# Graph messages and a mixture of experts on one core: six groups of nodes instead of five, dispatched in steps

## The edit

The 49 windows are split 6, 10, 10, 9, 8, 6 instead of 12, 11, 10, 9, 7. With a padding for 8 experts in each group this makes 19, 27, 27, 25, 23 and 19 expert tiles, 140 in all, where there were 31, 29, 27, 25 and 21, 133 in all. The expert tiles begin in slots 25, 42, 62, 80, 95 and 108 instead of 33, 52, 72, 90 and 103, and the last window is combined in slot 123 instead of 119. In slots 97, 98 and 99 there are no expert tiles. The dispatch of a group is spread over slots, two windows in each, and starts in slots 26, 36, 56, 74, 90 and 101 (before, all of a group in slot 31, 50, 70, 88 or 101). The ring falls back to seven places at pack 12 instead of 24. The expert weights W1 are loaded two tiles ahead instead of one, and the node rows for the combining one window ahead.

```diff
--- before.py
+++ after.py
@@ -1,3 +1,4 @@
+import math
 from contextlib import ExitStack
 
 import concourse.bass as bass
@@ -22,14 +23,16 @@
 UN = COLS // 2
 PERM = 7
 EXTRA = 5
-EARLY = 24
+EARLY = 12
 SPILL = (20, 21, 22, 23)
 NS = 12
 NREC, NLOCKB, NX, NXG, NXO, NXR, NW1 = 8, 4, 4, 16, 3, 4, 3
-GROUPS = (12, 11, 10, 9, 7)
-SCATTER_LAGS = (8, 5, 5, 5, 4)
-FFN_LAG = 2
-FFN_RATES = (2, 2, 2, 3, 3)
+GROUPS = (6, 10, 10, 9, 8, 6)
+SCATTER_LAGS = (15, 5, 5, 5, 5, 4)
+SCATTER_RUN = 2
+BEGIN_LAGS = (14, 11, 11, 11, 10, 6)
+FFN_RATES = (2, 2, 2, 2, 2.5, 3)
+QUIET = 3
 COMBINE_LAG = 3
 
 
@@ -89,13 +92,16 @@
     begin_at, done_at, slot = [], [], 0
     steps = {}
     for g in range(len(GROUPS)):
-        slot = max(slot, last_pack[g] + SCATTER_LAGS[g] + FFN_LAG)
+        slot = max(slot, last_pack[g] + BEGIN_LAGS[g])
         begin_at.append(slot)
-        left = list(range(tiles_of[g] + 2))
-        while left:
-            take = FFN_RATES[g]
-            steps[slot] = [(g, j) for j in left[:take]]
-            left = left[take:]
+        first, j = slot, 0
+        while j < tiles_of[g] + 2:
+            if PACKS - 1 <= slot < PACKS - 1 + QUIET:
+                first += 1
+            else:
+                upto = min(math.floor((slot - first + 1) * FFN_RATES[g]), tiles_of[g] + 2)
+                steps[slot] = [(g, k) for k in range(j, upto)]
+                j = upto
             slot += 1
         done_at.append(slot - 1)
     combine_at, at = [], 0
@@ -107,7 +113,10 @@
     combine_in = {}
     for w in range(WINDOWS):
         combine_in.setdefault(combine_at[w], []).append(w)
-    scatter_in = {last_pack[g] + SCATTER_LAGS[g]: g for g in range(len(GROUPS))}
+    scatter_in = {}
+    for w in range(WINDOWS):
+        g = group_of[w]
+        scatter_in.setdefault(last_pack[g] + SCATTER_LAGS[g] + (w - starts[g]) // SCATTER_RUN, []).append(w)
 
     spill_dram = nc.dram_tensor("put_by", (len(SPILL) * P, PSIZE), F32).ap()
     h_dram = nc.dram_tensor("h_rows", (WINDOWS * P, HROW), F32).ap()
@@ -452,14 +461,14 @@
                                          bass.IndirectOffsetOnAxis(ap=rec_o[:, 0:1].bitcast(I32), axis=0)
                                          ).then_inc(over_got, 16)
 
-                def scatter(g_):
-                    pool.wait_ge(rows_ready, g_ + 1)
-                    for w in range(starts[g_], ends[g_]):
-                        rows = rows_of(w)
-                        for k in range(2):
-                            g.indirect_dma_start(xs_dram[g_],
-                                                 bass.IndirectOffsetOnAxis(ap=pos_i[0:rows, k, w:w + 1], axis=0),
-                                                 xg[0:rows, w % NXG, :], None).then_inc(sent[g_ % 2], 16)
+                def scatter(w):
+                    g_, rows = group_of[w], rows_of(w)
+                    if w == starts[g_]:
+                        pool.wait_ge(rows_ready, g_ + 1)
+                    for k in range(2):
+                        g.indirect_dma_start(xs_dram[g_],
+                                             bass.IndirectOffsetOnAxis(ap=pos_i[0:rows, k, w:w + 1], axis=0),
+                                             xg[0:rows, w % NXG, :], None).then_inc(sent[g_ % 2], 16)
 
                 def gather_outputs(w):
                     g_ = group_of[w]
@@ -492,10 +501,10 @@
                         rounds = pool.value_load(over_rounds[0:1, 0:1], min_val=1, max_val=OVF_MAX)
                         with pool.Fori(0, rounds) as r:
                             gather_over(r + 1, False)
-                    if i in scatter_in:
-                        if scatter_in[i] == 0:
+                    for w in scatter_in.get(i, ()):
+                        if w == 0:
                             pool.wait_ge(zeroed, 16 * len(GROUPS))
-                        scatter(scatter_in[i])
+                        scatter(w)
                     for w in combine_in.get(i, ()):
                         gather_outputs(w)
 
@@ -634,6 +643,7 @@
                     for j in range(3):
                         load_rows(g, j)
                     load_w1(g, 0)
+                    load_w1(g, 1)
 
                 def store_y(g, j):
                     n = first_tile[g] + j
@@ -648,6 +658,7 @@
                                  ).then_inc(reloaded[n], 16)
 
                 def load_x2(w):
+                    sp.wait_ge(x2_out[w % NX], 16 * (w // NX + 1))
                     if w >= NXO:
                         sp.wait_ge(out_out[w % NXO], 16 * (w // NXO))
                     sp.dma_start(xo[:, w % NXO, :], x2_dram[w * P:(w + 1) * P, :]).then_inc(xo_in[w % NXO], 16)
@@ -669,15 +680,17 @@
                             sp.dma_start(x2_dram[(w - 1) * P:w * P, :], xw[:, (w - 1) % NX, :]
                                          ).then_inc(x2_out[(w - 1) % NX], 16)
                     for w in combine_in.get(i, ()):
-                        sp.wait_ge(x2_out[w % NX], 16 * (w // NX + 1))
-                        load_x2(w)
+                        if w == 0:
+                            load_x2(0)
+                        if w + 1 < WINDOWS:
+                            load_x2(w + 1)
                     for g, j in steps.get(i, ()):
                         if j == 0:
                             begin(g)
                         if j + 3 < tiles_of[g]:
                             load_rows(g, j + 3)
-                        if j + 1 < tiles_of[g]:
-                            load_w1(g, j + 1)
+                        if j + 2 < tiles_of[g]:
+                            load_w1(g, j + 2)
                         if j >= 2:
                             store_y(g, j - 2)
                     for w in combine_in.get(i, ()):
```

## What the kernel has to compute

```python
def _L0_gnn_ref(x, edge_index, edge_weight, node_lock, W, b):
    ...
    W_eff = jnp.where(norm_all_in > 1e-08, W_pruned, W)
    h = x @ W_eff.T
    src, dst = (edge_index[0], edge_index[1])
    locked = jnp.zeros((n,), dtype=bool).at[node_lock].set(True)
    lock = locked[dst] | (src == dst)
    msg = edge_weight[:, None] * h[src]
    norm_feat_msg = jnp.linalg.norm(msg, axis=1)
    norm_all_msg = jnp.sum(norm_feat_msg) / msg.shape[0]
    mask0 = (norm_feat_msg < THR_A * norm_all_msg) & ~lock
    msg = jnp.where(mask0[:, None], 0.0, msg)
    out = jax.ops.segment_sum(msg, dst, num_segments=n) + b
    return out

def _L0_ffn_ref(x, gamma, beta, Wr, br, W1, b1, W2, b2):
    ...
    logits = jnp.einsum('bsd,de->bse', xn, Wr) + br
    top_vals, top_idx = jax.lax.top_k(logits, K)
    w = jax.nn.softmax(top_vals, axis=-1)
    ...
    for e in range(E):
        h = jax.nn.gelu(jnp.einsum('bsd,dh->bsh', xn, W1[e]) + b1[e], approximate=False)
        y_e = jnp.einsum('bsh,hd->bsd', h, W2[e]) + b2[e]
        y = y + y_e * w_full[..., e, None]
    return y

x = x + _L0_gnn_ref(_layernorm(x, axis=-1), edge_index, edge_weight, L0_gnn_node_lock, L0_gnn_W, L0_gnn_b)
x = x + _L0_ffn_ref(_layernorm(x, axis=-1)[None], L0_ffn_gamma, ...)[0]
```

## Baseline

| | before |
|---|---|
| time, median of 3 runs | 1699.03 us (1698.3 to 1700.09) |
| profiled execution, own time | 1702.28 us |
| profiled execution, span | 1700.3 us |
| TensorE matmul busy | 1240.4 us (73%) |
| GpSimd busy | 1100.6 us (65%) |
| VectorE busy | 930.8 us (55%) |
| ScalarE busy | 712.6 us (42%) |
| gathers of h, instructions and mean into the ring | x792, 976 ns |
| mean rate of all DMA | 197 GB/s |

### Profiler output for the unedited kernel

One profiled execution on the slowest core, in us unless ns is written; L12 is line 12 of the kernel. 1 busy time (PEld: TensorE's weight loads), 2 busy tenths in 40 slices (PEclk: granted clock), 3 DMA queues, 4 the chain that ended last, 5 costly groups with the idle time before them and its releaser, 6 DMA issues.

```text
span 1700.3 us, 24698 instructions
## 1 busy us (share of the span) xinstructions
PE 1240.4 (73%) x6776; PEld 1065.8 (63%) x6776; DVE 930.8 (55%) x2945; ACT 712.6 (42%) x1890; POOL 1100.6 (65%) x1123
## 2 busy tenths in 40 slices
PE   5797776776763699987498888368988569980891
PEld 2576665665653588876377777257877458870790
DVE  7779996666662455554355555345555444532331
ACT  5640003555542556654355564335554435530220
POOL 5227777777777777756777777777777777305103
PEclk9985556788877799999699999679998879995896
DMA  9355974474473678764578784368886468632763
GB/s 324 129 149 170 362 250 129 126 242 126 131 219 119 189 237 249 240 196 132 171 240 257 239 260 140 124 201 244 258 255 184 131 198 274 214 120 86 228 225 97
DMA packets 208178, 334.39 MB, mean 197 GB/s; under 512 B 37500, under 2 KB 137667, under 8 KB 206635
## 3 DMA queue, kind: packets, MB, share of 16 engines
q1 hardware_dynamic: 147883, 183.22, 32.4%
q0 software_dynamic: 52608, 142.00, 29.5%
q10 hardware_dynamic: 7552, 7.60, 1.4%
HBM read 259.10 MB, written 79.99 MB: 199 GB/s over the span
## 4 chain that ended last, share of the span: by engine, by line
PE 30%; DVE 20%; POOL 19%; ACT 12%; issue 12%; DMA 6%; ACTq 1%; SPq 1%; DVEq 0%; POOLq 0%
POOL ring L426 11%; PE ps L770 9%; PE ps L832 8%; ACT keep L922 7%; PE ps L819 7%; POOL slot_inputs L460 5%; DVE work L1154 4%; DVE work L1150 3%; PE ps L724 3%; DMA ring<-h_rows,recs 3%; ACT L947 2%; DMA big<-in_L_ffn_W_dram 1%; DVE work L1147 1%; POOL work L474 1%; DVE S L1222 1%
## 5 line engine op out<-in xcount | busy, mean ns | idle before, releaser
L426 POOL DMA_INDIRECT ring<-h_rows,recs x792 | 772.6, 976 | 241.3 <-issue 233.7
L922 ACT ACTIVATE keep<-lockb,coef 128x128 f32<-128x128 f32 x882 | 349.9, 480 | 327.8 <-DVE coef L1215 327.8
L770 PE MATMUL ps<-ring,S 128*128 128x256 f32 x1584 | 400.2, 412 | 42.8 <-DVE S L1222 42.8
L770 PEld LDWEIGHTS ps<-ring,S 128*128 128x128 f32 x1584 | 325.0, 208 | 97.4 <-DVE S L1222 45.9
L1222 DVE SCALAR_TENSOR_TENSOR S<-iota_row,coef,keep 128x128 f32<-128x128 f32 x882 | 295.6, 352 | 86.9 <-ACT keep L922 59.1
L819 PE MATMUL ps<-work,big 128*128 128x128 f32 x2128 | 274.7, 285 | 4.2 <-DMA big<-in_L_ffn_W_dram 3.1
L832 PE MATMUL ps<-big,work 128*128 x1064 | 256.4, 384 | 24.1 <-ACT work L947 22.3
L819 PEld LDWEIGHTS ps<-work,big 128*128 128x128 f32 x2128 | 263.2, 201 | 6.4 <-DMA big<-in_L_ffn_W_dram 4.6
L832 PEld LDWEIGHTS ps<-big,work 128*128 128x128 f32 x1064 | 193.7, 192 | 50.6 <-issue 29.5
L1324 DVE TENSOR_TENSOR work<-ps,b_b 128x256 f32<-128x256 f32 x133 | 56.4, 424 | 295.8 <-PE ps L832 293.1
L947 ACT ACTIVATE work<-ps,param_cols 128x128 f32<-128x128 f32 x532 | 149.2, 370 | 154.2 <-PE ps L819 153.1
(11 more groups left out here) (208 smaller groups left out, 1160.6 us busy)
## 6 DMA issues: line engine op xcount, KB each, us to landing
big<-in_L_ffn_W_dram SPq DMA_DIRECT2D x133, 512.0 KB, 5.1
big<-slot_inputs SPq DMA_DIRECT2D x133, 128.0 KB, 4.0
slot_outputs<-work SPq DMA_DIRECT2D x133, 128.0 KB
ring<-h_rows,recs POOLq DMA_INDIRECT x792, 3.7
h_rows<-ring SPq DMA_DIRECT2D x7, 899.5 KB, 5.3
xw<-x_rows SPq DMA_DIRECT2D x49, 128.0 KB, 4.1
x_rows<-xw SPq DMA_DIRECT2D x49, 128.0 KB, 4.0
work<-x_rows SPq DMA_DIRECT2D x49, 128.0 KB, 3.0
```

What stands on the lines that cost most here:

```text
L426: g.indirect_dma_start(places[q][:, u, :], None, h_dram, bass.IndirectOffsetOnAxis(ap=idx[:, half * UN + u, 0:1], axis=0)).then_inc(gather ...
L770: pe.matmul(ps[:, w % 2, 0:D], S[:, t % NS, :], places[place_of[i]][:, u, 0:D], start=(c == 0), stop=(c == COLS - 1)).then_inc(messages_up, 1)
L922: act.activation(keep[:, i % 2, u, :], lockb[:, w % NLOCKB, :], ACT.Identity, scale=coef[:, i % 2, 5, u:u + 1], bias=coef[:, i % 2, 4, u:u ...
```

## Timing with the edit

The kernel needs nearly the same time, 0.35% more.

| | before | after |
|---|---|---|
| time, median of 5 runs | 1700.09 us (1698.3 to 1701.75) | 1706.65 us (1703.06 to 1708.38) |
| ratio, 95% interval | | 1.0035 [1.0022, 1.0048] |
| profiled execution, span | 1700.3 us | 1701.3 us |
| last gather issued | 1461.7 us | 1477.8 us |
| messages of pack 97 done | 1500.8 us | 1498.7 us |

The change made the kernel slower by 0.35%. The profiled execution of the changed kernel is the fastest of its five (1703.06 us), that of the kernel before, with 1702.28 us, lies above all five timed ones, so the two traces differ by only 1.0 us; they show how that small difference comes about, but not each microsecond of the 6.6 between the medians.

The account below looks back on a forecast made before the run. The prediction took GpSimd's gather issuing and, beside two expert tiles a pack, TensorE as alternating limits; 11 us gained up to pack 97 and 19 us lost behind it gave about 1707 us, range 1678 to 1730.

Parts of the forecast that it names:

- the second dispatch: Second group's dispatch: GpSimd there at about 580 us, row numbers at about 618 us, a stop of nearly 40 us.
- The last gather: GpSimd's last gather, put at 1470 to 1480 us, with about 6 transfers (7.5 us) fewer to issue up to pack 97.
- First term that was off: End of pack 97's messages, put at about 1490 us against 1501 us before.
- Second term that was off: Behind pack 97, before the next expert tiles: 34 us for routing.
- The other terms of that part: Behind pack 97: 73 us fifth group's tiles, 8 us to start the sixth, 71 us its tiles, 32 us combining.
- the gain up to pack 97: From the start to the end of pack 97's messages: 11 us gained.
- the loss behind it: From pack 97's end to the kernel's end: 218 us against 199 us, 19 us lost.
- The weights two tiles ahead: Expert tiles behind pack 97: the earlier weight loading was taken as included in the tile pace, without its own size.
- The rival of the prediction: Second dispatch: GpSimd's stop hardly comes, last gather near 1440 us, kernel about 1675 us; chance of any faster result 0.34.

## Looking back

### Why the prediction was right, and where two of its terms were not

The forecast was about 1707 us, 8 us slower; measured were 1706.65 us against 1700.09 us.

**The main cause.** GpSimd issues all indirect transfers (a mean of 976 ns each and 0.30 us between two), and what it has not gathered TensorE cannot sum. In the changed kernel it stops for 30.3 us and 11.7 us at the dispatch of the second and third group, against 17.3 us and 2.1 us before, and its last gather comes 16.1 us later. That uses up what the change wins behind it: TensorE needs 20.9 us instead of 39.1 us from the last gather to the end of pack 97, the last pack, which therefore ends only 2.1 us earlier. Behind pack 97 the change fills the wait of 37.4 us for the last group's rows, but puts 12 tiles more there, and loses 3.1 us. With dispatch and combining of the early groups put some slots later, and nothing else touched, the two stops are gone and the kernel takes 1664.2 us, 2.1% less than the kernel before; the last gather and the end of pack 97 both come 40.4 us earlier than in the changed kernel. So the stops are what turned a schedule that reaches 1664.2 us into a loss of 0.35%.

Not all of those 2.1% are the merit of the six groups. The kernel before has stops of its own (21.7 us ahead of its last gather, 19.4 us of them at the same two dispatches), and what it would gain without them was not run. Pack 97 ends 42.5 us earlier in the run without stops than in the kernel before; by the traces about 17 us of that are such stops (21.7 against 4.3 us), about 7.5 us are six transfers fewer ahead of the last gather, and 18.2 us are the shorter way from there to the end of pack 97.

**Why GpSimd stops there.** GpSimd needs about 11.3 us to gather a pack (nine transfers of 0.95 us with 0.30 us between two); beside two tiles a pack takes TensorE 12.9 us. During a stretch of tiles GpSimd therefore runs ahead, and it is packs ahead of VectorE's program order when it comes to a dispatch whose row numbers VectorE computes in its own slot. The prediction read this from the 17.3 us stop of the kernel before and put GpSimd at the second dispatch at about 580 us and the row numbers at about 618 us; the trace shows 581.7 us (612.0 less the wait of 30.3) and 612.0 us. The dispatch is not the only place: with it alone moved three slots on, GpSimd stopped 38.0 us at the first group's combining, and the kernel took 1711.3 us.

**The last gather.** Predicted 1470 to 1480 us, measured 1477.8 us. In the traces it comes about so: six transfers fewer ahead of it (6 x 1.25 = 7.5 us), stops of 47.1 us instead of 21.7 us (those over 2 us, 5.1 us of them a place in the ring at 419 us), and a start 2.0 us earlier: -7.5 + 25.4 - 2.0 = 15.9 us, against 16.1 us measured. The prediction had one stop of nearly 40 us in it, at the second dispatch. That stop was 30.3 us, since the row numbers came 6 us sooner than put and GpSimd 2 us later; the 11.7 us at the third dispatch and the 5.1 us for a place in the ring were not in it at all. So the mechanism was right, but that its sum met the last gather was in part luck.

**First term that was off: the end of pack 97.** It was put at about 1490 us and came at 1498.7 us. The prediction let TensorE follow the last gather by 10 to 20 us, but two of the fifth group's slots of tiles stand between the last packs, and it followed by 20.9 us (before: 39.1 us, beside three tiles a pack). The gain up to there was 2.1 us instead of 11 us.

**Second term that was off: the routing of the sixth group.** The prediction charged 34 us from pack 97 to the next tile. It took 12.9 us (1498.7 to 1511.6 us): the first tile had no wait for its rows, the schedule has no tiles in slots 97 to 99 that VectorE would have to work ahead of the routing, and TensorE's waits in those 12.9 us are 4.0, 0.5 and 3.7 us, for ScalarE's and VectorE's steps of the routing. The other terms of that part were 78.0 us for the fifth group's tiles, 3.2 us to start the sixth, 77.6 us for its tiles and 30.9 us of combining, for the predicted 73, 8, 71 and 32. Its sum was 202.6 us, not 218 us, a loss of 3.1 us against the 199.5 us before, not 19 us.

**So the size was right partly by luck.** Gain and loss were both put too high, the gain up to pack 97 by 9 us and the loss behind it by 16 us, and these cancel in part. The traces differ by 1.0 us, not by the 8 us of the sum; the medians differ by 6.6 us, since the profiled execution of the kernel before was 2.2 us above its median and that of the changed kernel 3.6 us below. So that the sum comes within a microsecond of the measured median is luck. That the expected gain is eaten at GpSimd is shown by the run without stops; that the loss is 0.35% rather than nothing is not explained by the traces to the microsecond.

**More tiles.** Beside the packs no cost of them showed: with six unused tiles taken out of the second and fourth group the kernel did not get faster but took 1716.0 us. That schedule also combines earlier, which put four more transfers ahead of GpSimd's last gathers and moved the last one 10.8 us back. Behind pack 97 tiles cost nearly their full time: with six taken out of the last two groups the kernel took 1685.5 us, 21.2 us less by the medians, or 3.5 us a tile. The change has 38 tiles there instead of 26, which at 3.74 us is 45 us, and that is what it pays for the removed wait of 37.4 us.

**The weights two tiles ahead** were counted in the pace but not sized. With W1 loaded one tile ahead the changed kernel takes 1715.4 us, so the second tile is worth about 9 us; without it the rest of the change would have lost about 15 us.

**The rival of the prediction** said that if GpSimd's stop hardly came, the last gather would fall near 1440 us and the kernel end at about 1675 us. The stop came, 30.3 us long. The run that took the stops away, by a later dispatch and combining and not by earlier tiles, bears out its price: 1437.4 us and 1664.2 us.

### What to carry to other kernels

Find the engine whose stops are never made up; here it looks only 65% busy, less than TensorE, in part because the 0.30 us between its transfers is not counted: where it issues without a stop it shows 76 us of 100. Then ask of every wait in its program order how far ahead of the others it will be when it comes there: a schedule that gives other engines more to do lets the issuing engine run further ahead, into a dispatch or a combining whose data are not ready. Move all such points together: here moving the dispatch alone handed the stop to the combining, and only both together removed it. And look for such stops in the kernel before as well, so that a gain from removing them is not credited to another part of the change.

### What the runs showed of the hardware

Beside the packs an indirect transfer of 128 rows cost GpSimd the same at two very different shares of busy DMA engines: in the changed kernel it issued 80 of them between 900 and 1000 us at a DMA share of 0.49, and 80 between 1000 and 1100 us at a share of 0.81. Early in the kernel before, from 215 to 240 us, the same transfers took 1.12 to 1.31 us; no run here shows why. The landing comes later, 3.5 us from issue in the median of the changed kernel. The Trainium skill, "Perfetto Trace Analysis", section "DMA Instruction — SWDGE (GPSIMD)", says that such an instruction ends in the profile when its descriptors are written, not when the data are moved; the 976 ns beside 3.5 us agree with it.
